# An audio tower on one core: a planner that queues its transfers, reordered first loads, and a leaner spill of q and k

## The diff under test

Five things change together. The planner's model of a transfer: before, each had a fixed lag; after, each carries its kilobytes, and all go one behind another through one ring of 285 KB per us. The planned durations of ScalarE, of issues and of some reductions are changed as well, so that the order of all engines is computed anew. The loads of the bias rows (`row`), the ranks and the ALiBi rows become steps of the plan with a start of their own, where they stood behind the second to fourth weight piece; the weights of layer 0 get later starts; GpSimd waits for the bias rows only at their first use; the bias rows go to all 128 partitions instead of 125. Each of q's and k's halves is spilled once (high and low: two writes) where one of the parts was written twice (three writes). The rows of the q and k weights are permuted on the host so that the four heads of a fill lie next to each other in DRAM for each of a head's dimensions. The zero rows that the first four fills of the last stage load cover only q's half.

```diff
 def act_us(n):
-    return .12 + n / 1200
+    return .145 + n / 1096
+LAND, KB_US = 1.0, 285
...
+        if eng == "sp":
+            s.lag = LAND + kb / KB_US + .5
...
+    for what, kb in (("row", 896), ("rank", 4), ("ali", 635)):
+        job = (what, 0)
+        add(job, "sp", .5, kb=kb)
...
-            add(("xin", J), "sp", .5, lag=3.0, take=[("h", (J, "x"))])
+            add(("xin", J), "sp", .5, kb=375, take=[("h", (J, "x"))])
-            x = [add(("xld", J), "sp", .5, [("xst", (p - 1, s))], lag=3.0, take=[("x", J)])] * NT
+            x = [add(("xld", J), "sp", .5, [("xst", (p - 1, s))], kb=384, take=[("x", J)])] * NT
-            add(("spill", J, m), "sp", 1.6, [("ql", J, m)], lag=3.0, drop=[("b", k)])
+            add(("spill", J, m), "sp", .95, [("ql", J, m)], kb=376, drop=[("b", k)])
-            add(("fill", U), "sp", 2.0 if fin else 1.5, [("spill", J, half), ("spill", J, half + 2)],
-                ("fill", (J, g - 1)) if g else None, lag=3.5, take=[("qk", U)])
+            add(("fill", U), "sp", 2.0 if fin else 1.4,
+                [("spill", J, half), ("spill", J, half + 2)] + [("ali", 0)] * fin,
+                ("fill", (J, g - 1)) if g else None, kb=600 if fin else 1128, take=[("qk", U)])
-                    add(("mx", U, j, i), "dve", dve_us(n), [k], drop=[("bank", k)])
+                    add(("mx", U, j, i), "dve", dve_us(n) + .18 * fin, [k], drop=[("bank", k)])
...
-        begin["w", c] = {"W": -100, "0": -90, "1": begin[0, 6], "2": begin[1, 4]}.get(
-            name[0] if name[0] == "W" else name[-1], begin[1, 8])
+        begin["w", c] = {"W": -100, "qkv0": 1, "0": 12, "1": begin[0, 6], "2": begin[1, 4]}.get(
+            name[0] if name[0] == "W" else name if name == "qkv0" else name[-1], begin[1, 8])
+    begin["row", 0], begin["rank", 0], begin["ali", 0] = .5, begin[0, 3], begin[0, 5]
...
-    free["dve"], free["pool"], free["sp"] = 8.5, 2.0, 2.0
+    free["dve"], free["pool"], free["sp"] = 8.5, 2.0, 2.5
...
+            lag = s.lag
+            if e == "sp":
+                ring = max(ring, now + us + LAND) + s.kb / KB_US
+                lag = ring - now - us + .5
             order[e].append(k)
             free[e] = now + us
-            events += [(now + us, "free", k), (now + us + s.lag, "done", k)]
+            events += [(now + us, "free", k), (now + us + lag, "done", k)]
...
-        scr = [nc.dram_tensor(f"scr_{l}", [2, 3, 2, 128, TP], F32, kind="Internal").ap() for l in range(SCRATCH)]
+        scr = [nc.dram_tensor(f"scr_{l}", [2, 4, 128, TP], F32, kind="Internal").ap() for l in range(SCRATCH)]
...
-                    if late and p:
-                        what, done = late.pop(0)
-                        if what == "row":
-                            sp.dma_start(row[0:TT], small["row"].partition_broadcast(TT)).then_inc(done, 16)
+                if kind == "row":
+                    sp.dma_start(row, small["row"].partition_broadcast(128)).then_inc(row_in, 16)
...
-                    for r, part in enumerate((b_hi, b_lo, b_hi) if x == 0 else (b_hi, b_hi, b_lo)):
-                        sp.dma_start(to[half, r, x], part[n][:].bitcast(F32)).then_inc(sems[f"spilled{n}"], 16)
+                    for r, part in enumerate((b_hi, b_lo)):
+                        sp.dma_start(to[half, 2 * x + r], part[n][:].bitcast(F32)).then_inc(sems[f"spilled{n}"], 16)
...
-                    of = scr[(NB * J[0] + J[1]) % SCRATCH][half].rearrange("r x (j d) t -> r d (x j) t", j=4)
-                    for r in range(3):
-                        sp.dma_start(qk_st[n][d * r:d * r + d].rearrange("p x j t -> p (x j) t").bitcast(F32),
-                                     of[r, at:at + d]).then_inc(sems[f"st_in{n}"], 16)
+                    of = scr[(NB * J[0] + J[1]) % SCRATCH][half].rearrange("r (d j) t -> d r (j t)", j=4)
+                    for r, (q, k_) in enumerate(((0, 2), (1, 2), (0, 3))):
+                        sp.dma_start(qk_st[n][d * r:d * r + d].rearrange("p x j t -> p x (j t)").bitcast(F32),
+                                     of[at:at + d, q:k_ + 1:k_ - q]).then_inc(sems[f"st_in{n}"], 16)
...
-                            sp.dma_start(qk_st[n][3 * d + 4:MROW].rearrange("p x j t -> p (x j t)").bitcast(F32),
-                                         ali[20:].rearrange("(r x) n -> r (x n)", x=2)).then_inc(sems[f"st_in{n}"], 16)
+                            sp.dma_start(q_st[n][3 * d + 4:MROW].rearrange("p j t -> p (j t)").bitcast(F32),
+                                         ali[20:]).then_inc(sems[f"st_in{n}"], 16)
...
-            pool.wait_ge(row_in, 16)
+            row_here = False
...
+                        if not row_here:
+                            pool.wait_ge(row_in, 16)
+                            row_here = True
...
+    def by_four(a):
+        a = np.asarray(a)
+        return a.reshape(-1, 4, 32, *a.shape[1:]).swapaxes(1, 2).reshape(a.shape)
```

More of the change, by code:

```diff
@@ L110, in __init__, with add @@
         self.eng, self.us, self.lag, self.job, self.mode = eng, us, lag, job, mode
-        self.needs, self.behind, self.take, self.drop = [], [], [], []
+        self.needs, self.behind, self.take, self.drop, self.kb = [], [], [], [], 0
 def network():
     steps = {}
-    def add(key, eng, us, needs=(), behind=None, lag=None, take=(), drop=(), mode=None):
+    def add(key, eng, us, needs=(), behind=None, lag=None, take=(), drop=(), mode=None, kb=0):
         s = steps[key] = Step(eng, us, LAG[eng] if lag is None else lag, job, mode)
-        s.needs, s.take, s.drop = list(needs), list(take), list(drop)
+        s.needs, s.take, s.drop, s.kb = list(needs), list(take), list(drop), kb
+        if eng == "sp":
+            s.lag = LAND + kb / KB_US + .5
         s.behind = [] if behind is None else [behind]
         return key
+    for what, kb in (("row", 896), ("rank", 4), ("ali", 635)):
+        job = (what, 0)
+        add(job, "sp", .5, kb=kb)
     split = {}
@@ L128, in network @@
         rows, n = WAT[name][2], (kts[1] - kts[0]) * (cols[1] - cols[0])
-        add(("wl", c), "sp", .5, lag=2.2 + n * 512 / 180e3, take=[("pt", ("w", c))])
+        add(("wl", c), "sp", .5, kb=n * rows / 256, take=[("pt", ("w", c))])
         add(("wh", c), "act", .15 + n / 1200, [("wl", c)])
@@ L139, in network @@
             split[name].append(
-                add(("bd", c), "dve", .2 if f1 else .6, [("bm", c)],
+                add(("bd", c), "dve", .2 if f1 else .6, [("bm", c), ("row", 0)],
                     drop=[("bank", ("bm", c, 0))] + ([] if f1 else [("rt", ("lnb", c)), ("bank", ("bm", c, 1))])))
@@ L163, in network @@
                          drop=[("b", ("up", J, m)) for m in range(MT)] if i == NT - 1 else [])
-                x.append(add(("dn", J, i), "dve", dve_us(D), [k], drop=[("bank", k)]))
+                x.append(add(("dn", J, i), "dve", dve_us(D), [k, ("row", 0)], drop=[("bank", k)]))
         else:
-            x = [add(("xld", J), "sp", .5, [("xst", (p - 1, s))], lag=3.0, take=[("x", J)])] * NT
+            x = [add(("xld", J), "sp", .5, [("xst", (p - 1, s))], kb=384, take=[("x", J)])] * NT
         def norm(w, x):
@@ L265, in network @@
                 x.append(add(("f2r", J, i), "dve", dve_us(D), [k, ("xb", J, 1)], drop=[("bank", k)]))
-            add(("xst", J), "sp", .5, x, lag=3.0, drop=[("x", J)])
+            add(("xst", J), "sp", .5, x, kb=384, drop=[("x", J)])
         else:
@@ L272, in network @@
             p1 = add(("gate", J), "pe", .35, [("sc", J)], take=[("bank", ("gate", J))], drop=[("rt", ("sc", J))])
-            add(("gt", J), "dve", 1.15, [("gate", J)], drop=[("bank", ("gate", J))])
+            add(("gt", J), "dve", 1.15, [("gate", J), ("rank", 0)], drop=[("bank", ("gate", J))])
             if sort:
-                add(("hst", J), "sp", .7, [("ln", J, 1, i) for i in range(NT)], lag=3.0, drop=[("h", (J, 1))])
-                add(("xst", J), "sp", 1.0, [("xb", J, 1), ("gt", J)], lag=3.0, drop=[("x", J)])
+                add(("hst", J), "sp", .95, [("ln", J, 1, i) for i in range(NT)], kb=375, drop=[("h", (J, 1))])
+                add(("xst", J), "sp", 1.4, [("xb", J, 1), ("gt", J)], kb=387, drop=[("x", J)])
                 continue
@@ L285, in network @@
                         steps["mo", J, i, e].behind.append(("mo", J, i, e - 1))
-            add(("xst", J), "sp", .5, [("mo", J, i, NE // 2 - 1) for i in range(NT)], lag=3.0, drop=[("x", J)])
+            add(("xst", J), "sp", .95, [("mo", J, i, NE // 2 - 1) for i in range(NT)], kb=375, drop=[("x", J)])
     job = ("moe", -1)
     kept = [(x, (FIN, s)) for s in range(NS) for x in ("xst", "hst")]
-    add(("sld", 0), "sp", 1.5, kept, lag=3.0, take=[("pt", ("sort", 0)), ("h", ("sort", 0))])
+    add(("sld", 0), "sp", 1.4, kept, kb=415, take=[("pt", ("sort", 0)), ("h", ("sort", 0))])
     add(("run", 0), "dve", 4.0, [("sld", 0)])
@@ L387, in plan @@
     ready, free, order = {e: [] for e in engines}, dict.fromkeys(engines, 0.0), {e: [] for e in engines}
```

(25 more changed lines are left out.)

## The program it belongs to

```python
x = relu(x.reshape(16, 375, 256) @ W1.T + b1) @ W2.T + b2
for l in range(2):
    h = ln(x, ln1_g[l], ln1_b[l])
    q, k, v = (heads(h @ W[l].T + b[l], 8) for W, b in ((Wq, bq), (Wk, bk), (Wv, bv)))
    x = x + merge(softmax(q @ k.T * 32 ** -0.5) @ v) @ Wo[l].T + bo[l]
    h = ln(x, ln2_g[l], ln2_b[l])
    x = x + relu(h @ Fw1[l].T + Fb1[l]) @ Fw2[l].T + Fb2[l]
q, k, v = heads(layernorm(x) @ w_in.T, 16)
x = x + merge(softmax(q @ k.T * 0.25 + alibi_causal) @ v) @ w_out.T
h = layernorm(x)
chosen = argmax(h @ gate_w.T)
x = x + h + expert_w[chosen] @ h
```

## Baseline

| what | before |
|---|---|
| time, median of 3 (lowest to highest) | 2312.03 us (2311.97 to 2324.64) |
| profiled execution: time, span | 2322.32 us, 2320.6 us |
| granted TensorE clock, mean | 0.936 |
| busy: TensorE, weight load, VectorE, ScalarE, GpSimd | 2062.3, 1524.1, 1527.8, 1190.2, 633.1 us |
| DMA packets, volume | 199,930, 304.19 MB |
| packets under 2 KB | 181,103 |
| HBM read, written | 164.47 MB, 140.65 MB |

### Its profile

One profiled execution on the slowest core, in us unless ns is written; L12 is line 12 of the kernel. 1 busy time (PEld: TensorE's weight loads), 2 busy tenths in 40 slices (PEclk: granted clock), 3 DMA queues, 4 the chain that ended last, 5 costly groups with the idle time before them and its releaser, 6 DMA issues.

```text
span 2320.6 us, 42351 instructions
## 1 busy us (share of the span) xinstructions
PE 2062.3 (89%) x15446; PEld 1524.1 (66%) x15446; DVE 1527.8 (66%) x4596; ACT 1190.2 (51%) x2668; POOL 633.1 (27%) x649
## 2 busy tenths in 40 slices
PE   4899999999998898899999779999999899886878
PEld 4877777776776566666666557666666666674656
DVE  5666776766777477666776567666666566773646
ACT  2356555554554565555655446556556555424341
POOL 3212232322221021121111122222222222245675
PEclk9899999999998898989999889999999999977999
DMA  3654536363654528545646466566566666535532
GB/s 112 190 131 114 153 85 158 88 174 101 167 156 142 129 88 215 153 136 145 162 127 180 97 156 154 116 127 127 117 130 136 118 121 117 105 91 116 130 113 66
DMA packets 199930, 304.19 MB, mean 131 GB/s; under 512 B 22638, under 2 KB 181103, under 8 KB 199531
## 3 DMA queue, kind: packets, MB, share of 16 engines
q1 hardware_dynamic: 190779, 276.36, 49.6%
q0 software_dynamic: 8944, 25.11, 3.8%
HBM read 164.47 MB, written 140.65 MB: 131 GB/s over the span
## 4 chain that ended last, share of the span: by engine, by line
PE 57%; DMA 18%; DVE 10%; issue 4%; SPq 4%; ACT 3%; POOL 3%; POOLq 0%; DVEq 0%; ACTq 0%
PE ps L955 23%; PE ps L1119 8%; DMA xres<-xkeep 8%; PE ps L1061 7%; PE ps L1089 7%; PE ps L1123 7%; DMA xkeep<-xres 2%; DMA scr<-b_lo 2%; DVE const L1563 2%; SPq L884 2%; PE ps L1030 2%; DVE ps L1567 2%; DMA qk_st<-ali 2%; DMA qk_st<-scr 1%; SPq L870 1%
## 5 line engine op out<-in xcount | busy, mean ns | idle before, releaser
L1340 ACT ACTIVATE stage<-ps 125x375 f32<-125x375 f32 (+1 forms) x1216 | 533.8, 505 | 302.8 <-PE ps L1089 290.1
L1061 PE MATMUL ps<-qk_st 96*125 96x376 f32 (+2 forms) x1536 | 450.1, 352 | 54.9 <-DVE const L1563 28.8
L1563 DVE TENSOR_REDUCE const<-ps 125x1 f32<-125x375 f32 x768 | 390.6, 541 | 134.7 <-PE ps L1061 130.9
L1567 DVE CUSTOM_DVE_ANT_0 ps<-ps,const 125x125 f32<-125x125 f32 (+2 forms) x768 | 309.4, 436 | 197.2 <-PE ps L1061 195.4
L1089 PE MATMUL ps<-qk_st 100*125 100x376 f32 (+2 forms) x1536 | 386.0, 340 | 8.6 <-ACT qk_st L1327 5.4
L1061 PEld LDWEIGHTS ps<-qk_st 96*125 96x125 f32 x1536 | 268.6, 195 | 170.5 <-issue 67.7
L1119 PE MATMUL ps<-stage,vs 125*32 125x375 f32 (+2 forms) x3072 | 301.3, 466 | 13.2 <-POOL stage L1814 8.4
L1089 PEld LDWEIGHTS ps<-qk_st 100*125 100x125 f32 x1536 | 251.2, 193 | 92.6 <-issue 40.6
L1123 PE MATMUL ps<-stage,const 125*32 125x375 f32 (+2 forms) x3072 | 289.4, 450 | 0.0
L1762 POOL TENSOR_TENSOR a_lo<-rt,a_hi 128x375 fp32r<-128x375 f32 x96 | 96.3, 1003 | 550.8 <-ACT a_hi L1278 550.6
L955 PE MATMUL ps<-w_hi,a_lo 128*125 128x256 f32 (+1 forms) x672 | 214.1, 319 | 24.0 <-DVE const L1563 17.4
(11 more groups left out here) (133 smaller groups left out, 3385.6 us busy)
## 6 DMA issues: line engine op xcount, KB each, us to landing
scr<-b_hi SPq DMA_DIRECT2D x384, 188.0 KB, 2.5
qk_st<-scr SPq DMA_DIRECT2D x192, 376.0 KB
scr<-b_lo SPq DMA_DIRECT2D x192, 188.0 KB, 2.7
qk_st<-scr SPq DMA_DIRECT2D x192, 188.0 KB
xkeep<-xres SPq DMA_DIRECT2D x32, 384.0 KB
xres<-xkeep SPq DMA_DIRECT2D x32, 384.0 KB, 7.2
hn<-xT_dram SPq DMA_DIRECT2D x16, 375.0 KB, 4.8
keep<-hn SPq DMA_DIRECT2D x12, 360.0 KB
```

The source lines that it names most:

```text
L1061: pe.matmul(bank(*k)[0:TT, 0:cols], q_st[n][0:MROW, j, TT * i:TT * i + TT], k_st[n][0:MROW, j, 0:cols], start=True, stop=True).then_inc(se ...
L1340: act.activation(pt[SLOT["pt", (U, kt)]][0:TT, j:j + w, q0:T], src[:, :, q0 % 2:q0 % 2 + T - q0], ACT.Exp, scale=SCALE[p]).then_inc(sems[" ...
L1563: dve.tensor_reduce(to, bank("S", *at)[0:TT, 0:T], AX.X, ALU.max, negate=True).then_inc(sems["s_max"], 1)
L1567: dve.tensor_tensor_reduce(out=bank("S", *at)[0:TT, 0:cols], in0=bank("S", *at)[0:TT, 0:cols], in1=mask[0:TT, T - cols:T], scale=-1.0, sca ...
```

## On the chip

The edit hardly moved the run time (+0.37%).

The changed kernel takes 2324.8 us (median of 20 runs, 2315.52 to 2330.56), the kernel before 2314.45 us (median of 20, 2307.31 to 2326.71). The ratio is 1.0037, with a 95% interval of 1.0023 to 1.0051: slower by about 9 us by the ratio (10 by the medians), and clear of the noise.

What follows compares the result with a forecast made beforehand. The prediction took TensorE to bound the kernel, 2062.3 of 2320.6 us busy, so only idle or lower-clock time could be won. It summed 2312 - 9 (start) - 22 (middle) = 2281 us, range 2248 to 2312.

Steps and rivals of the forecast that it cites:

- 9 us at the start: First input tile, behind only W1 and W2, lands at about 9 us instead of 21.7; about 9 us saved.
- 22 us in the middle: Between 600 and 1400 us, leaner spills and earlier residual loads recover a quarter of TensorE's idle time: 22 us.
- the last stage left alone: Last stage, taken as bound by sorting and tile latency: no gain or loss counted.
- the sum of 87 us from 600 to 1400: TensorE's idle time between 600 and 1400 us, read as 18 to 34 us in each 200 us, about 87 us.
- a worse packing of the middle stages or of the sparse tail: Rebuilt greedy order costs 15 us for each 200 us of two stretches, beyond the start's gain: 2335 us; slower, chance 0.1.

## Review

### Why the prediction was wrong: the gain came, and the new order gave it back in the last stage

The prediction was 2281 us, from 9 us at the start and 22 us in the middle, with the last stage left alone. The kernel took 2324.8 us, 0.37% over the one before. The main cause of this outcome is the new order of the last stage. With the new transfers and the old order the kernel took 2267 us, 0.979 of before: without the new order the change is worth 46 us (49 by the ratio). The new order, put on the same transfers, costs 58 us, more than this gain. With the old transfers and the new order the kernel took 2361 us, 1.020 of before.

1. **The middle: right, and too small.** The step was that leaner spills and loads that the planner times better would recover a quarter of TensorE's idle time there, 22 us. In the profiled executions the changed kernel reaches the second normalisation of sample 3 of the last stage at 1529.9 us where the kernel before did at 1598.6: 69 us ahead. With the old order and the new transfers that point lies at 1551.0 us, with the new order and the old transfers at 1558.7: so the transfers give 29 to 48 of the 69 us and the order 21 to 40, by which of the two is put in first. The wait of VectorE for residual loads fell from 109.4 to 32.6 us; with the old order and the new transfers it is still 93.3 us, and a residual load lands after 6.7 us (7.2 before, 3.8 in the changed kernel), so this part is the order's doing. (One reading of the prediction was off: from 1000 to 1200 us TensorE idles 15 us, not at least 18; the sum of 87 us from 600 to 1400 is right.) Up to here the planner that queues its transfers is the better one.

2. **Of the transfers, the number of writes counts; the size of the rows did not show in the landings.** With the third write of each spill put back, under the old order, the time rose from 0.979 to 0.988 of before, 22 us, give or take some 12. A fill, though, landed hardly sooner for reading 6 KB rows instead of 1.5 KB: from the start of its last issue to its last landing it took 7.2 us in layer 0 before and 7.0 after (medians of 32 fills), and in the last stage 5.6 us before and 5.4 after (60 fills). What the larger rows are worth in time was not tested by themselves. The Trainium skill, "DMA: Bandwidth & Descriptors", section "Specifications", gives 512 B as the least size for the full rate; the rows lie above that on both sides, and the nearly unchanged landings agree with it.

3. **The start: mis-sized.** The step was that the input tile, no longer behind other loads, saves about 9 us. The tile does come earlier: ScalarE begins to split it at 7.54 us, before at 21.80. But VectorE's fills of the staging buffers run to 20.8 us, and its split of W1 begins at 20.89 us where it began at 23.60 before: 2.7 us. The first normalisation of sample 0 begins at 43.4 us instead of 46.4, and in the first 100 us TensorE ends 387 products against 353, at nearly the same busy time and a slightly higher clock (before, then after; columns as in the stretches above):

```profile
0.00:100.00 100.00, 62.64 (x353) 60.25 (x354) 58.53 (x143) 25.50 (x49) 31.87 (x32) 0.91 0.45 129
```

```profile
0.00:100.00 100.00, 63.06 (x387) 61.29 (x387) 64.43 (x155) 29.96 (x60) 34.48 (x33) 0.93 0.39 123
```

That is a lead of 3 to 4 us (an estimate: 34 products at the 0.13 us each that TensorE took from 100 to 200 us), not 9. The tile had stood behind four weight pieces, not two. And the order of the loads was not what held it most: the bias rows were. With the old order, but with the bias rows loaded into 128 partitions instead of 125, the tile landed at 13.9 us instead of 21.7, VectorE began to split W1 at 18.7 us, and the first normalisation began at 41.3 us, no later than in the changed kernel.

4. **The last stage: the step that failed.** The prediction left it alone, as bound by sorting and by the latency of tiles. But every order is rebuilt from the new durations, and the loss is all there. From that point of sample 3 to the same point of sample 12 the new order takes 447.2 us where the old one takes 429.4 with the same transfers, and the tail after sample 12 takes 341.2 where the old one takes 294.8. That is 18 + 46 = 64 us lost, against 21 gained by the order before that, and accounts for the 43 us between the two profiled spans (2318.3 and 2275.2; of these two executions one is among the quickest of its kernel and the other the slowest of its own, so their distance is less than the 58 us of the comparisons). The old transfers show the same: 452.6 and 349.5 us under the new order, 434.1 and 287.8 under the old.

5. **How the tail loses it.** After the sort two kinds of work remain: 43 expert tiles, each a gather, a few products and a store, where TensorE has to wait for the gather; and the last dense samples, whose attention and experts are TensorE work that could fill those waits. Here are the stores of the tiles, GpSimd's indirect writes (its busy time and their number, then the clock, DMA share and GB/s of the stretch), first before, then after:

```profile
2200.00:2250.00 50.00, 9.54 (x9) 0.88 0.40 122
2250.00:2300.00 50.00, 9.08 (x9) 0.99 0.28 78
2300.00:2321.00 21.00, 3.01 (x3) 0.96 0.24 63
```

```profile
2150.00:2200.00 50.00, 9.30 (x10) 0.57 0.48 134
2200.00:2250.00 50.00, 9.43 (x10) 0.65 0.27 62
2250.00:2300.00 50.00, 1.02 (x1) 0.97 0.00 1
```

TensorE's wait for the gathered tokens (total us, times, longest), before from 2200 to 2300 us and after from 2150 to 2250:

```profile
PE ps L1214 <- DMA stage<-keep,const: 4.9, 6, 1.4
```

```profile
PE ps L1223 <- DMA stage<-keep,const: 21.4, 13, 6.1
```

Before, tiles are stored up to the end, and the clock in these stretches is 0.88 to 0.99. After, the tiles run with little beside them, at a clock of 0.57 and 0.65, and dense sample 14 reaches its second normalisation only at 2267 us. Before, it reached that at 2240, though there the first gather came 46 us later. Then no tile is left to hide behind it. The chain that ended last, at the end of the changed kernel, is one run of dense products:

```profile
2274.92 9.27 PE ps L964 x48
2284.84 1.40 PE ps L964 x6
2286.25 2.59 PE ps L964 x12
2289.58 23.90 PE ps L964 x102
```

Spreading the due times of the tiles, and nothing else, with every order alike up to the first gather, took the time to 2296 us, 28 us under the changed kernel. So the order of the tail alone makes the difference between slower than before and faster than before.

6. **Why the planner built this order.** With one term taken out, the 0.18 us added to each row maximum of the last stage, the kernel took 2276 us, 42 us under the changed kernel: samples 4 to 12 fell to 437.9 us and the tail to 308.4. So the changed durations of the last stage, this one at least, led to it. That the term is wrong is not what was shown: the accumulator read that follows each maximum does take 141 ns (below). A duration nearer to the chip gave a worse order, since the planner picks step by step by due times and never compares whole plans. Its own simulation, run on the host from the kernels' code, shows it. `PLANNED` holds the time at which a plan ends: 2328 us for the changed kernel, 2296 with the due times spread, 2234 without the term. (The 2149 us of the kernel before rest on the old durations and lags.) Played through the changed kernel's durations and its one ring, the old order ends at 2303 us, the order made without the term at 2294, and the changed kernel's own at 2329. So by its own reckoning the planner built an order some 25 us worse than the one that it replaced, which could be read before any run. Why the scores wait longer for fills in samples 4 to 12 under the new order stays open: the kernel without this term still waited 73 us for them.

```profile
L1576 DVE DVE_READ_ACCUMULATOR2_ANT const<- x768: 129/141/148, 1265.8 to 2234.6; 125x1 f32 x192
```

The prediction did name the way in which it failed, a worse packing of the middle stages or of the sparse tail, at 2335 us (its terms, 2312 - 9 + 30, give 2333); it was given one chance in ten, though everything that a greedy planner emits was being redrawn.

### What to carry to other kernels

When a change rebuilds the order of a whole program, price the new order as a term of its own, beside the removed work: here the transfers were worth 46 to 49 us and the order cost 58. If the order comes from a simulation, play the old order through the new model too: here that put the new one 25 us behind. In a tail of two kinds of work, one bound by transfer latency and one by TensorE, see that both end together; a stretch in which one runs alone at a low clock, followed by one in which the other runs alone, is the sign in the profile. And put a new order and a new data layout to the test apart, since each hid the other's effect.

### What the runs showed of the hardware that was not expected

A load of the bias rows (875 KB) into 125 partitions held up the queue far longer than the same rows into 128. The 768 KB of weights right behind it landed 12.4 us after the piece ahead of both with 125 partitions, and 4.0 to 5.2 us after it in the six kernels that load 128, whatever their order.

A fill of about 1.1 MB into 96 partitions, in three transfers, took 7.2 us from the start of its last issue to its last landing when it read rows of 1.5 KB and 7.0 us with rows of 6 KB, though the packets of the queue fell from 190,779 to 107,849. A spill that wrote only the high and the low part landed in 2.0 and 2.2 us where the three writes had 2.5 and 2.7; part of that is the order, since with the old order and two writes it was 2.2 and 2.5.
